# Cross-attention and gated linear attention on one core: own orders for the first, full and last turns, and log counts in the exponent

## The diff under test

Six things change. (1) The mask product and the count transposes go. Stage a makes LNC, the log of the counts with -1e30 where a count is zero: a logarithm on ScalarE, a comparison and an addition on GpSimd. Stage b adds it to the scores in PSUM while it takes the maximum, one operation for each head. (2) The exponentials hold the counts, so the transposed rows are only copied, 640 elements at a time, two groups of heads on VectorE and two on ScalarE. (3) The loads of x and of the indices have a stage of their own, one turn ahead; there are five stages, and 36 turns instead of 35. (4) Each engine has three orders: turns 0 to 4, turns 5 to 32, and turns 33 to 35. (5) The setup is cut into pieces that stand among the work of the first turns. (6) Many operations stand elsewhere in the orders, and some waits that another wait implies are gone.

```diff
-LAG = 3
+LAG = 4
+FILL = 5
...
-            for i in range(2):
-                pe.matmul(SA[:, i, 0:2 * NKV], minus[:, :], MASK[t % 2][:, :].unsqueeze(1).to_broadcast([P, 2, NKV]),
-                          start=True, stop=False, skip_group_check=True)
...
+        def maxima(t, out):
+            for h in range(GH):
+                s = score_banks[:, h // 2, h % 2, :]
+                last = dve.tensor_tensor_reduce(s, s, LNC[t % 2][:, :], -1.0, LARGE, ALU.add, ALU.min, out[:, h:h + 1])
+            return last
...
-                dve.tensor_reduce(MAXS[:, 0, :].rearrange("p (a h) -> p a h", a=2), score_banks, AX.X, ALU.max, negate=True).then_inc(s_b_max, 1)
+            maxima(b, MAXS[:, 0, :]).then_inc(s_b_max, 1)
...
-                dve.tensor_tensor(PR[0][:, :], MA[:, 3 * P:4 * P], COUNTT[b % 2][:, 1, :], ALU.mult).then_inc(s_b_probr, 1)
-                dve.tensor_tensor(PT[0][:, :, :], TA[:, :].rearrange("p (h q) -> p h q", h=GH), COUNTT[b % 2][:, 0, :].unsqueeze(1).to_broadcast([P, GH, P]), ALU.mult).then_inc(s_b_probs, 1)
+            dve.tensor_copy(PT[0][:, :], ROWS).then_inc(s_b_probs, 1)
...
+            act.activation(PT[1][:, :], ROWS, ACT.Copy).then_inc(s_b_probs_act, 1)
...
-                act.activation(COUNTR[:, :, :], COUNT[:, P:NPAD].unsqueeze(2).to_broadcast([P, RPAD, GH]), ACT.Copy).then_inc(s_a_counts_act, 1)
-                act.activation(COUNTT[a % 2][:, :, :], spares, ACT.Copy).then_inc(s_a_countt, 1)
-                act.activation(MASK[a % 2][:, :], COUNT[:, 0:NKV], ACT.Relu, bias=const("masked"), scale=MASKED).then_inc(s_a_counts_act, 1)
+            act.activation(LN[:, :], COUNT[:, 0:NKV], ACT.Ln, bias=const("tiny")).then_inc(s_a_lncount, 1)
...
+            pool.tensor_scalar(OFF[:, :], COUNT[:, 0:NKV], 0.5, MASKED, ALU.is_lt, ALU.mult).then_inc(s_a_off, 1)
+            pool.tensor_tensor(LNC[a % 2][:, :], LN[:, :], OFF[:, :], ALU.add).then_inc(s_a_counts_pool, 1)
...
-            pe_tiles(i, i - 1, i - 2, i - 3)
+            turn = i, i - 1, i - 2, i - 3, i - 4
+            if i < FILL:
+                pe_first_tiles(*turn)
...
+            elif i <= TILES:
+                pe_tiles(*turn)
...
+            else:
+                pe_last_tiles(*turn)
```

More of the change, by code:

```diff
@@ L144, in program @@
         XNT = sb("XNT", [P, KD, P])
-        MASK = two("MASK", [P, NKV], bf16)
-        COUNTT = two("COUNTT", [P, 2, P])
+        LN = sb("LN", [P, NKV])
+        OFF = sb("OFF", [P, NKV])
+        LNC = two("LNC", [P, NKV])
         QT = sb("QT", [P, KD, P])
@@ L648, in sp_w_slabs @@
             sp.wait_ge(s_wrows, 32)
-            for n, part in enumerate(W_SLABS):
-                sp.dma_start(ZW[n * GR:(n + 1) * GR, :, :].rearrange("r g w -> r (g w)"),
-                             w_dram[part * GR:(part + 1) * GR, :]).then_inc(s_zw, 16)
+            for first, end in W_RUNS:
+                part = W_SLABS[first]
+                sp.dma_start(ZW[first * GR:end * GR, :, :].rearrange("r g w -> r (g w)"),
+                             w_dram[part * GR:(part + end - first) * GR, :]).then_inc(s_zw, 16)
         def sp_v_store():
@@ L849, in pe_tiles @@
[L849 to L856, removed]
+                exp_transposes(EXPS[:, 0]).then_inc(s_b_exps_ps, 1)
+            if a >= 0:
                 if a == 0:
-                    pe_k_first()
@@ L880, in pe_tiles @@
                 inner(KG1T, Q1).then_inc(s_d_a1_ps, 1)
[L881 to L893, removed]
+            if b >= 0:
+                pe.wait_ge(s_b_ot, 4 * b + 1)
+                exp_transposes(EXPS[:, 1]).then_inc(s_b_exps_ps, 1)
+            if c >= 0:
                 pe.wait_ge(s_c_hidden, 3 * c + 3)
                 pairs(C0, lambda k, p: WG[:, cols(p)], lambda k: HID2[:, :]).then_inc(s_c_zg_ps, 1)
[L896 to L908, removed]
-                v_product(XMT[c % 2]).then_inc(s_c_v_ps, 1)
-            if 0 <= b < TILES:
+            if b >= 0:
+                pe.wait_ge(s_b_probs_act, 2 * b + 1)
+                values(b, 1, PT[1]).then_inc(s_b_values, 1)
                 pe.wait_ge(s_b_exps1_2, b + 1)
@@ L913, in pe_tiles @@
                 pe.wait_ge(s_b_ot, 4 * b + 2)
-                exp_transposes(0).then_inc(s_b_exps_ps, 1)
-            if 0 <= c < TILES:
+                exp_transposes(EXPS[:, 0]).then_inc(s_b_exps_ps, 1)
+            if d >= 0:
+                transposes(D0, flat(KG1T[:, :, :]), NP).then_inc(s_d_k1t_ps, 1)
+            if a == 0:
+                pe_v_first()
+            if d >= 0:
+                inner(KG2T, QG2).then_inc(s_d_a2_ps, 1)
+            if c >= 0:
+                pe.wait_ge(s_c_zmin, 3 * c + 1)
+                v_product(XMT[c % 2]).then_inc(s_c_v_ps, 1)
+            if b >= 0:
+                pe.wait_ge(s_b_probs, 2 * b + 2)
+                values(b, 2, PT[0]).then_inc(s_b_values, 1)
+            if d >= 0:
+                pe.wait_ge(s_d_tokens, 2 * d + 1)
+                transposes(D0, flat(KG2T[:, :, :]), NP).then_inc(s_d_k2gt_ps, 1)
+            if c >= 0:
                 if c == 0:
-                    pe.wait_ge(s_zw, 16 * len(W_SLABS))
+                    pe.wait_ge(s_zw, 16 * len(W_RUNS))
                 pe.wait_ge(s_c_zslabs, 48 * c + 48)
@@ new lines, in pe_last_tiles @@
+        def pe_last_tiles(l, a, b, c, d):
+            if b < TILES:
+                pe.wait_ge(s_a_qslabs, 48 * b + 48)
+                scores(b, 0).then_inc(s_b_scores, 1)
+            if d < TILES:
+                pe.wait_ge(s_c_ls, d + 1)
+                pairs(D0, lambda k, p: LS3[d % 2][:, 0, cols(p)], lambda k: cum_half).then_inc(s_d_g1_ps, 1)
+                pe.wait_ge(s_d_out, d)
+                pairs(D1, lambda k, p: WQ[:, k, cols(p)], lambda k: XMT[d % 2][:, k, :], KD).then_inc(s_d_q1_ps, 1)
+                pairs(D2, lambda k, p: WK[:, k, cols(p)], lambda k: XMT[d % 2][:, k, :], KD).then_inc(s_d_k1_ps, 1)
+                pe.wait_ge(s_d_exp1, 5 * d + 5)
+                pe.wait_ge(s_d_q1, d + 1)
+                gate_products(LS3[d % 2], CUME[d % 2]).then_inc(s_d_g2_ps, 1)
+            if c < TILES:
+                pe.wait_ge(s_c_xm, c + 1)
+                transposes(C0, XM[:, :], KD).then_inc(s_c_xmt_ps, 1)
+            if b < TILES:
+                pe.wait_ge(s_b_exps0_0, b + 1)
+                scores(b, 1).then_inc(s_b_scores, 1)
+                exp_transposes(EXPS[:, 0]).then_inc(s_b_exps_ps, 1)
+            if c < TILES:
+                pe.wait_ge(s_c_xmt, c + 1)
+                hidden(XMT[c % 2]).then_inc(s_c_hidden_ps, 1)
+            if d < TILES:
+                pe.wait_ge(s_d_k1, d + 1)
+                pairs(D2, lambda k, p: WQKB[:, cols(p)], lambda k: HQ[d % 2][:, :]).then_inc(s_d_q2_ps, 1)
+            if b < TILES:
+                pe.wait_ge(s_b_probs, 2 * b + 1)
+                values(b, 0, PT[0]).then_inc(s_b_values, 1)
+            if c < TILES:
+                pe.wait_ge(s_c_hidden, 3 * c + 2)
+                pe.transpose(C0[:, 0:P], HID2[:, :], ident).then_inc(s_c_logit_ps, 1)
+            if d < TILES:
+                pe.wait_ge(s_d_exp2, 2 * d + 2)
+                transposes(D0, flat(K2[d % 2][:, :, :]), NP).then_inc(s_d_k2t_ps, 1)
+            if b < TILES:
+                pe.wait_ge(s_b_exps, 4 * b + 2)
+                scores(b, 2).then_inc(s_b_scores, 1)
+                pe.wait_ge(s_b_ot, 4 * b + 1)
+                exp_transposes(EXPS[:, 1]).then_inc(s_b_exps_ps, 1)
+            if d < TILES:
+                pe.wait_ge(s_d_q2, d + 1)
+                inner(KG1T, Q1).then_inc(s_d_a1_ps, 1)
+            if c < TILES:
+                pe.wait_ge(s_c_hidden, 3 * c + 3)
+                pairs(C0, lambda k, p: WG[:, cols(p)], lambda k: HID2[:, :]).then_inc(s_c_zg_ps, 1)
+            if d < TILES:
+                pe.wait_ge(s_d_kg2, d + 1)
+                transposes(D0, flat(KG1T[:, :, :]), NP).then_inc(s_d_k1t_ps, 1)
+            if b < TILES:
+                pe.wait_ge(s_b_probs_act, 2 * b + 1)
+                values(b, 1, PT[1]).then_inc(s_b_values, 1)
+            if d < TILES:
+                pe.wait_ge(s_d_at1, d + 1)
+                inner(KG2T, QG2).then_inc(s_d_a2_ps, 1)
+                pe.wait_ge(s_d_tokens, 2 * d + 1)
+                transposes(D0, flat(KG2T[:, :, :]), NP).then_inc(s_d_k2gt_ps, 1)
+            if b < TILES:
+                pe.wait_ge(s_b_ot, 4 * b + 2)
+                exp_transposes(EXPS[:, 0]).then_inc(s_b_exps_ps, 1)
+                scores(b, 3).then_inc(s_b_scores, 1)
+            if c < TILES:
+                pe.wait_ge(s_c_zmin, 3 * c + 1)
+                v_product(XMT[c % 2]).then_inc(s_c_v_ps, 1)
+            if b < TILES:
+                pe.wait_ge(s_b_probs, 2 * b + 2)
+                values(b, 2, PT[0]).then_inc(s_b_values, 1)
+            if d < TILES:
+                pe.wait_ge(s_d_tokens, 2 * d + 2)
+                pe.wait_ge(s_d_at2, d + 1)
+                kv_products(VM[d % 2])
+            if c < TILES:
+                pe.wait_ge(s_c_zslabs, 48 * c + 48)
```

(148 more changed lines are left out.)

1438 lines of the change are left out of this document (1027 added, 411 removed).

## What the kernel has to compute

```python
c_kv = x_kv @ W_kv_down.T
c_sel = c_kv[jnp.arange(b)[:, None, None], indices]
kv = (c_sel @ W_kv_up.T).reshape(b, nq, K, 2, H, HD)
scores = jnp.einsum('bqhd,bqkhd->bqkh', q, k) * SCALE
attn = jax.nn.softmax(scores, axis=2)
out = jnp.einsum('bqkh,bqkhd->bqhd', attn, v).reshape(b, nq, d)
x = x + out @ W_out.T
```

```python
o = gla_b(q1, k1, v, gk1) + gla_be(q_e, k_e, v, gk_e).sum(axis=1)
o = o * lax.rsqrt(jnp.mean(o * o, axis=-1, keepdims=True) + EPS) * norm_w
x = x + (o * (g * jax.nn.sigmoid(g))).reshape(B, L, H * DV) @ Wo
```

## The kernel as it stood

| | before |
|---|---|
| median of 3 runs | 1234.39 us |
| profiled execution | 1232.89 us, span 1231.5 us |
| TensorE matmul busy | 1167.0 us, 95% |
| TensorE weight load busy | 947.9 us, 77% |
| VectorE busy | 977.6 us, 79% |
| ScalarE busy | 913.7 us, 74% |
| GpSimd busy | 645.2 us, 52% |
| TensorE in the chain that ended last | 87% |

### One profiled run, no edit

How to read it: one execution, slowest core, us unless ns; L and a number is a source line. 1 busy time by engine, 2 the same in 40 slices (tenths; PEclk the granted TensorE clock), 3 DMA queues, 4 the chain that set the end, 5 groups by cost and what they waited for, 6 DMA issues and landing times.

```text
span 1231.5 us, 30891 instructions
## 1 busy us (share of the span) xinstructions
PE 1167.0 (95%) x12256; PEld 947.9 (77%) x12256; DVE 977.6 (79%) x2026; ACT 913.7 (74%) x2290; POOL 645.2 (52%) x642
## 2 busy tenths in 40 slices
PE   3579999999999999999999999999999999999986
PEld 2457888887788887778888777888877788878864
DVE  5668888888888888888888888888888888878652
ACT  3478777778778777877877787787778778777761
POOL 5436554456555445655544565554456555435553
PEclk7899999999999999999999999999999999999999
DMA  6232212213221221223122122113312211211111
GB/s 204 79 111 50 52 39 59 53 45 97 50 53 38 59 57 42 59 50 93 36 59 57 42 58 50 48 43 77 77 42 59 50 46 45 60 45 48 30 26 23
DMA packets 79174, 71.14 MB, mean 58 GB/s; under 512 B 33017, under 2 KB 63679, under 8 KB 79030
## 3 DMA queue, kind: packets, MB, share of 16 engines
q1 hardware_dynamic: 78598, 68.22, 21.9%
q10 hardware_dynamic: 432, 0.95, 0.2%
HBM read 37.89 MB, written 13.94 MB: 42 GB/s over the span
## 4 chain that ended last, share of the span: by engine, by line
PE 87%; DMA 3%; ACT 3%; POOL 2%; SPq 2%; DVE 2%; issue 1%; POOLq 0%; DVEq 0%; ACTq 0%
PE F L383 14%; PE TA L698 5%; PE F L751 5%; PE F L377 5%; PE F L803 5%; PE F L778 5%; PE F L739 5%; PE F L814 5%; PE F L669 3%; PE F L808 3%; PE SA L687 3%; PE SA L692 3%; PE F L974 3%; PE MA L705 3%; PE F L795 3%; PE TA L377 3%
## 5 line engine op out<-in xcount | busy, mean ns | idle before, releaser
L1348 POOL TENSOR_TENSOR ZREST<-HID,ZPARTS 128x128 f32<-128x128 f32 x32 | 13.8, 431 | 216.2 <-ACT ZPARTS L1219 216.2
L1381 POOL TENSOR_TENSOR LS<-LS,ZABS 128x1024 f32<-128x1024 f32 x32 | 75.5, 2359 | 57.8 <-ACT ZABS L1292 57.8
L679 DVE TENSOR_REDUCE PACKED<-HOT 128x19 int32<-128x1216 bf16 x64 | 92.2, 1440 | 0.1
L698 PE MATMUL TA<-CONST,EXPS 128*128 128x128 f32 x512 | 87.5, 294 | 0.8 <-ACT OT L1284 0.8
L1335 POOL CAST IW<-IDX 128x64 f32<-128x64 int32 x32 | 7.6, 238 | 142.2 <-DMA IDX<-idx_dram 142.2
L687 PE MATMUL SA<-MASK,minus 128*128 128x308 bf16 x256 | 73.0, 298 | 6.8 <-DMA QS<-q_dram 4.9
L1369 POOL TENSOR_TENSOR QM<-QD,ISEXPT 128x1024 f32<-128x1024 f32 x32 | 76.0, 2374 | 4.6 <-DMA QD<-QG 4.5
L698 PEld LDWEIGHTS TA<-CONST,EXPS 128*128 128x128 f32 x512 | 72.0, 208 | 6.5 <-issue 5.1
L1371 POOL TENSOR_TENSOR AT<-AT 128x1024 f32<-128x1024 f32 x32 | 76.0, 2375 | 0.8 <-DVE AT L1069 0.8
L1372 POOL TENSOR_TENSOR QM<-QD,ISEXPT 128x1024 f32<-128x1024 f32 x32 | 76.0, 2376 | 0.0
L692 PE MATMUL SA<-KNOW,QS 128*128 128x154 bf16 x512 | 73.2, 232 | 0.0
(11 more groups left out here) (275 smaller groups left out, 3957.3 us busy)
## 6 DMA issues: line engine op xcount, KB each, us to landing
QD<-QG SPq DMA_DIRECT2D x128, 128.0 KB, 2.4
QS<-q_dram SPq DMA_DIRECT2D x64, 192.0 KB, 3.2
q_dram<-QPARTS SPq DMA_DIRECT2D x32, 192.0 KB, 2.1
XA<-x_dram SPq DMA_DIRECT2D x32, 128.0 KB, 2.2
QS<-q_dram SPq DMA_DIRECT2D x32, 128.0 KB, 2.3
XB<-x_dram SPq DMA_DIRECT2D x32, 128.0 KB, 3.1
out_dram<-OUT SPq DMA_DIRECT2D x32, 128.0 KB, 1.7
EG<-EGP SPq DMA_DIRECT2D x128, 4.0 KB, 1.8
```

The lines of the kernel that those rows point to most:

```text
L679: return dve.tensor_reduce(PACKED[:, r], HOT[:, r, :], AX.X, ALU.add)
L698: pe.transpose(TA[:, cols(hh)], EXPS[:, e, 0:P, hh], ident)
```

## On the chip

The kernel now needs 3.1% less time.

The changed kernel takes 1194.58 us (median of 4 runs, 1192.55 to 1200.22) against 1233.45 us; the ratio is 0.9693, 95% interval 0.9657 to 0.9728, so 38.9 us less. The profiled execution took 1194.67 us, with a span of 1193.4 us.

A forecast was written before the change was run, and what follows sets the result against it. The prediction took TensorE to bound the kernel where the change acts: 1234 - 40 (TensorE's removed work) + 5 (new waits) - 10 (start and end) = 1189 us, range 1165 to 1214.

The forecast's parts named there:

- TensorE bounds the full turn, and a mask product costs 0.13 us: Between 200 and 600 us TensorE is busy 397.35 of 400 us; eight mask products cost 1.07 us a turn.
- The 0.1 us each that the prediction gave them: On TensorE, the two count transposes removed from each turn were estimated at 0.1 us each.
- VectorE trades evenly and stays near 83%: On VectorE, 7.0 us a turn of reductions and probability products go out, 7.2 us of fused operations and copies come in.
- the 0.35 us of the estimate: On VectorE, each of sixteen fused add-and-minimum operations over 154 elements takes some 0.35 us, judged from the nearest row.
- VectorE did not become the bound: Against the rival: fused operations at 0.7 us make VectorE the bound, about 37.5 us a turn, about 1260 us; slower 0.07.
- Less slack makes waits, 5 us off the gain: With less slack on VectorE and ScalarE, a few waits arise, taking 5 us off the gain.
- the 1.25 us of the removed work: On TensorE, eight mask products and two count transposes leave each turn, 1.25 us; 32 tiles give 40 us.
- The start and the end give back about 10 us: Setup in pieces, rows loaded ahead and separate orders at start and end give back about 10 us; extra turn costs little.
- 35 were forecast over all tiles: Over 32 tiles, 40 us from TensorE's removed work, with 5 us taken off for waits.

## Looking back

### Why the prediction was right in its total and wrong in several terms

The main cause of the 38.9 us is TensorE's shorter instruction stream, in a kernel that TensorE bounds. With eight products of the mask's shape put back into each turn of the changed kernel it took 1223.48 us, 28.9 us more. But the shorter stream counts only together with the early loads and the new orders. The log counts put into the kernel before by themselves made it slower, 1277.35 us against 1234.02 us, and together with the early loads, and with one of ScalarE's copies two operations earlier, they took 1230.87 us, where the early loads without them took 1226.67 us. Nor do the shares add up: with only the loads of the rows put back into their own turn, the changed kernel took 1244.93 us, more than the kernel before, since VectorE's new order begins with these rows.

- "TensorE bounds the full turn, and a mask product costs 0.13 us." Right. The time between starts in the stream, not the 0.29 us of the record, was the price: 28.9 us over 256 products is 0.11 us. The count transposes were not put back by themselves. The 0.1 us each that the prediction gave them was high for the first of the two, which is followed by the second after 0.06 us (619.25 to 619.31 in the kernel before).
- "VectorE trades evenly and stays near 83%." The trade was even, the share was not. From start to start sixteen fused operations take 4.2 us a turn (0.27 us each, not the 0.35 us of the estimate) where four reductions took 2.8 us, and two copies take 1.5 us (one is 628.67 to 629.41) where four pairs of probability products took 3.2 us (one pair is 605.71 to 606.51): 5.7 us for 6.0 us. But VectorE's share of a full turn is 92%, for two reasons that the prediction left out. The same 30.3 us of work in a turn of 34.5 us are 88% already. And one tiny operation, VALS, grew from 0.36 to 2.0 us on average, as it now falls under a long operation of GpSimd. That VectorE did not become the bound was right, since the kernel with products put back on TensorE became slower by close to TensorE's price for them.
- "Less slack makes waits, 5 us off the gain." This term failed: there was no loss in the changed kernel. A full turn fell by 1.49 us, not by the 1.25 us of the removed work. The kernel with the products put back gives 0.93 us of it (35.45 against 34.52 us). The early loads alone took 0.35 us off the old full turn (36.01 to 35.66 us), and TensorE and its weight loads waited 18.4 us for the rows out of the norm before, and 0.9 us after. That the three add up to the 1.49 us (0.93, 0.35 and the transposes) is an estimate, as none was taken alone out of the changed kernel but the products. That the new orders keep the waits away was not in the prediction, and it is where the work of the change lies. With the old orders, log counts and early loads, moving the norm to the head of the turn left the full turn at 35.67 us, as another wait took the place of the one removed; only when two more operations of VectorE changed places at the boundary of the turns did the time fall by 12.0 us, to 1217.73 us.
- "The start and the end give back about 10 us." This term failed. The end gave 2.6 us and the start cost 6.1 us (tile 0's output addition at 129.5 instead of 123.4 us). The first turn with all stages took 44.4 us, from 86.6 to 131.0 us, where it took 35.6 us before. The five loads of the next batch of context keys and values stood in the one queue ahead of the transfers that GpSimd waits for in this turn (QD). With these loads behind the turn's own work the kernel took 1188.19 us, 6.4 us less, that turn took 40.0 us, and its granted clock (86.6 to 126.6 us) was 1.00, where it was 0.92 between 86.6 and 131.0 us. Tile 0's output addition then came at 125.1 us, still later than before the change.

In sum: the full turns gave 41.6 us where 35 were forecast over all tiles, the start and end took 3.5 us where 10 were to come back, and the forecast of 1189 us was 5.6 us low. That it came so near is in part luck, since the two errors have opposite signs.

What stays open: how the rest, from 1217.73 us to 1194.58 us, divides among the other moves, the three separate orders and the fifth stage. None of these was tried by itself, nor was the place of the four copies, two on VectorE and two on ScalarE. Nor is it shown that the clock in the first turns follows from the pauses of TensorE, or why the first turn with all stages stays at 40.0 us.

### What to carry to other kernels

When an engine is 99% busy, price what you remove by the distance between starts in its stream, and what you put on another engine likewise: busy times of records that overlap do not add. Then ask whether the dependent chains through the other engines can keep up: the products were worth 29 us in the new orders, while taking them away in the old ones, with all that replaces them, made the kernel slower. Look for the loop across the boundary of two turns (last product, VectorE's tail, next turn's first operand); a wait that is removed ahead of such a loop only moves. A prefetch for a later stage belongs behind the transfers that the present turn waits for, when both share one queue.

### What the runs showed of the hardware

A VectorE operation of four elements with both inputs in SBUF lasted 2.05 us in the changed kernel while GpSimd's addition in SBUF ran, and the two ended within 0.02 us of each other; the fused operation just before it, which has one input in PSUM and one in SBUF and writes to PSUM, kept its 0.36 us beside the same addition. First VectorE's timeline, then GpSimd's:

```profile
630.19 0.36 DVE L706 CUSTOM_DVE_ANT_0 SA<-SA,LNC 128x154 f32<-128x154 f32 x1
630.47 0.14 DVE L706 DVE_READ_ACCUMULATOR2_ANT MAXS<- 128x1 f32 x1
630.47 2.05 DVE L1409 SCALAR_TENSOR_TENSOR VALS<-LOGIT,RT,CONST 128x4 f32<-128x4 f32 x1
```

```profile
630.14 2.36 POOL L2113 TENSOR_TENSOR AT<-AT 128x1024 f32<-128x1024 f32 x1
```

Over the 28 full turns this operation took 0.22 to 2.27 us. The Trainium skill, page "SBUF — State Buffer", section "SBUF: two separate sides", says that VectorE and GpSimd share one pair of ports under an exclusive lock, held for a whole instruction, and that a VectorE operation with two SBUF inputs is among those that take it, against a GpSimd operation that reads SBUF; this trace agrees, with the 2.05 us beside the 2.36 us.

The add-and-minimum with an accumulated output is two instructions on VectorE, 351 ns and 143 ns in the means, and in a row of such pairs one starts 0.28 us after the other (630.19 to 630.47 us above, from one pair to what follows it). The Trainium skill, page "VectorE: DVE Perf Modes", section "Two Vector instructions with no wait between them", states that an operation that also writes out its accumulator is the main instruction and an accumulator read; the trace agrees.
